# The FFN attention's normalization moved from VectorE to ScalarE, and the causal mask from a TensorE matmul to a ScalarE copy into the score banks

### What is the reference?

```python
q = q * cos + rotate_half(q) * sin
k = k * cos + rotate_half(k) * sin
k = jnp.repeat(k, HQ // HKV, axis=1)
v = jnp.repeat(v, HQ // HKV, axis=1)
scores = jnp.einsum('bhqd,bhkd->bhqk', q, k) / jnp.sqrt(jnp.float32(D))
causal = jnp.tril(jnp.ones((S, S), dtype=bool))
scores = jnp.where(causal, scores, jnp.float32(-1000000000.0))
attn = jax.nn.softmax(scores, axis=-1)
o = jnp.einsum('bhqk,bhkd->bhqd', attn, v).transpose(0, 2, 1, 3).reshape(B, S, HQ * D)
x = resid + o @ wo
```

### Which lines change?

ACT now multiplies the exponentials by the inverted sums, in four instructions of 128x128 for a group (one for each head), where DVE used one of 128x512. ACT also copies the causal table into a score bank once its exponentials are read, and PE's four score matmuls accumulate onto that; PE's mask matmul and its bf16 table are gone. ACT's order of work becomes exp 0, normalize 0, exp 1, ..., and DVE inverts the sums of group 0 ahead of the maximum of group 1.

```diff
--- before.py
+++ after.py
@@ -131,7 +131,6 @@
         col = {k: tab[:, a:b] for k, (a, b) in COLS.items()}
         ident = col["ident"]
         before16 = sb("before16", [P, P], BF16)
-        causal16 = sb("causal16", [P, P], BF16)
         ident16 = sb("ident16", [P, P], BF16)
         ones16 = sb("ones16", [P, P], BF16)
         gates = sb("gates", [P, 3])
@@ -383,7 +382,6 @@
                 nc.vector.tensor_copy(before16[:], col["before"]).then_inc(xs["cast"], 1)
-                nc.vector.tensor_copy(causal16[:], col["causal"]).then_inc(xs["cast"], 1)
                 nc.vector.tensor_copy(ident16[:], ident).then_inc(xs["cast"], 1)
...
@@ -723,19 +721,14 @@
             def pe_scores(pe, b, u, g):
 
                 pe.wait_ge(fs["rope"], 5 * b + g + 2)
-                if g >= 2:
-                    pe.wait_ge(fs["exp"], 16 * b + 4 * (g - 1))
-                elif later(b):
-                    pe.wait_ge(fs["exp"], 16 * b - 8 + 4 * (g + 1))
-                nc.tensor.matmul(s_b[g % 2].rearrange("p (h s) -> p h s", h=GQ), ident16[:],
-                                 causal16[:].unsqueeze(1).to_broadcast([P, GQ, S]), start=True, stop=False)
+                pe.wait_ge(fs["masked"], 4 * b + g + 1)
                 for j in range(GQ):
                     last = nc.tensor.matmul(s_b[g % 2][:, j * S:(j + 1) * S], q_t[:, u, g * GQ + j], k_t[:, u, g],
-                                            start=False, stop=(j == GQ - 1))
+                                            start=False, stop=(j == GQ - 1), skip_group_check=True)
                 last.then_inc(fs["s"], 1)
 
             def pe_probs_transpose(pe, b, g):
-                pe.wait_ge(fs["norm"], 4 * b + g + 1)
+                pe.wait_ge(fs["norm"], 16 * b + 4 * g + 4)
                 if g or later(b):
                     pe.wait_ge(fs["pt"], 4 * b + g)
                 for j in range(GQ):
@@ -810,14 +803,29 @@
 
             def act_exp(act, b, g):
                 act.wait_ge(fs["max"], 4 * b + g + 1)
-                if g >= 2:
-                    act.wait_ge(fs["norm"], 4 * b + g - 1)
-                elif later(b):
-                    act.wait_ge(fs["norm"], 4 * b + g - 1)
+                if g >= 2 or later(b):
+                    act.wait_ge(fs["norm"], 16 * b + 4 * g - 4)
                 for j in range(GQ):
                     nc.scalar.activation(pr[:, g % 2, j], s_b[g % 2][:, j * S:(j + 1) * S], ACT.Exp,
                                          bias=negmax[:, g % 2, j:j + 1], accum_out=sums[:, g % 2, j:j + 1]
                                          ).then_inc(fs["exp"], 1)
+
+            def act_normalize(act, b, g):
+                act.wait_ge(fs["rinv"], 4 * b + g + 1)
+                if g or later(b):
+                    act.wait_ge(fs["ptp"], 4 * b + g)
+                for j in range(GQ):
+                    nc.scalar.activation(pn[:, j], pr[:, g % 2, j], ACT.Copy, scale=rsums[:, j:j + 1]
+                                         ).then_inc(fs["norm"], 1)
+
+            def act_mask(g):
+                nc.scalar.copy(s_b[g % 2].rearrange("p (h s) -> p h s", h=GQ),
+                               col["causal"].unsqueeze(1).to_broadcast([P, GQ, S])).then_inc(fs["masked"], 1)
+
+            def act_mask_again(act, b, g):
+
+                act.wait_ge(fs["exp"], 16 * b + 4 * g + 4)
+                act_mask(g)
 
             def act_probs(act, b, g):
                 act.wait_ge(fs["ptp"], 4 * b + g + 1)
@@ -869,16 +877,11 @@
                 nc.vector.tensor_reduce(negmax[:, g % 2], s_b[g % 2].rearrange("p (h s) -> p h s", h=GQ), AX.X, ALU.max,
                                         negate=True).then_inc(fs["max"], 1)
 
-            def dve_normalize(dve, b, g):
+            def dve_reciprocals(dve, b, g):
                 dve.wait_ge(fs["exp"], 16 * b + 4 * g + 4)
                 if g or later(b):
-                    dve.wait_ge(fs["norm"], 4 * b + g)
+                    dve.wait_ge(fs["norm"], 16 * b + 4 * g)
                 nc.vector.reciprocal(rsums[:], sums[:, g % 2]).then_inc(fs["rinv"], 1)
-                dve.wait_ge(fs["rinv"], 4 * b + g + 1)
-                if g or later(b):
-                    dve.wait_ge(fs["ptp"], 4 * b + g)
-                nc.vector.tensor_tensor(pn[:], pr[:, g % 2], rsums[:].unsqueeze(2).to_broadcast([P, GQ, S]), ALU.mult
-                                        ).then_inc(fs["norm"], 1)
 
             def dve_residual(dve, b):
                 R = 7 * b
@@ -1306,29 +1309,41 @@
                     if prep:
                         act_head_transpose(act, b + 1)
                     act_exp(act, b, 0)
+                    act_normalize(act, b, 0)
                     act_exp(act, b, 1)
                     if prep:
                         act_values(act, b + 1, 1 - u)
                     act_probs(act, b, 0)
+                    act_mask_again(act, b, 0)
+                    act_normalize(act, b, 1)
+                    act_mask_again(act, b, 1)
                     if route:
                         act_router_transpose(act, b - 1)
                     act_exp(act, b, 2)
                     act_weighed(act, b, 0)
                     act_probs(act, b, 1)
+                    act_normalize(act, b, 2)
                     if route:
                         act_route(act, b - 1)
                     act_weighed(act, b, 1)
                     act_probs(act, b, 2)
                     last = isinstance(b, int) and b == NB - 1
                     act_exp(act, b, 3)
+                    act_normalize(act, b, 3)
+                    if not last:
+                        act_mask_again(act, b, 2)
                     act_weighed(act, b, 2)
                     if last:
                         act_shared_gate(act, 0)
                     act_probs(act, b, 3)
                     if last:
                         act_shared_gate(act, 1)
+                    if not last:
+                        act_mask_again(act, b, 3)
                     act_weighed(act, b, 3)
 
+                act_mask(0)
+                act_mask(1)
                 act_head_transpose(act, 0)
                 act_values(act, 0, 0)
                 body(0, 0, route=False)
@@ -1400,25 +1415,25 @@
                     dve_max(dve, b, 0)
                     if route:
                         dve_residual(dve, b - 1)
+                    dve_reciprocals(dve, b, 0)
                     dve_max(dve, b, 1)
-                    dve_normalize(dve, b, 0)
                     if prep:
                         dve_rotate(dve, b + 1, 0)
                     if route:
                         dve_rms(dve, b - 1, 1 - u)
-                    dve_normalize(dve, b, 1)
+                    dve_reciprocals(dve, b, 1)
                     if prep:
                         dve_rotate(dve, b + 1, 1)
                     dve_max(dve, b, 2)
                     if route:
                         dve_router_max(dve, b - 1)
-                    dve_normalize(dve, b, 2)
+                    dve_reciprocals(dve, b, 2)
                     if prep:
                         dve_rotate(dve, b + 1, 2)
                     dve_max(dve, b, 3)
                     if route:
                         dve_choose(dve, b - 1)
-                    dve_normalize(dve, b, 3)
+                    dve_reciprocals(dve, b, 3)
                     if prep:
                         dve_rotate(dve, b + 1, 3)
                     if head:
```

More of the change, by code:

```diff
@@ L393, in _ @@
                 nc.vector.tensor_tensor(tgx[:], tanhs[:, 0:1], gates[:, 2:3], ALU.mult).then_inc(xs["cast"], 1)
-                dve.wait_ge(xs["cast"], 6)
+                dve.wait_ge(xs["cast"], 5)
                 for h in range(XH):
@@ L504, in _ @@
             def _(pe):
-                pe.wait_ge(xs["cast"], 6)
+                pe.wait_ge(xs["cast"], 5)
                 transpose_values(pe, 0, 0)
@@ L669, in build @@
             fs = {n: sem("f_" + n) for n in (
-                "wo", "init", "pool_init", "zr", "htp", "ht", "proj", "cs", "rope", "v", "s", "max", "exp", "rinv",
+                "wo", "init", "pool_init", "zr", "htp", "ht", "proj", "cs", "rope", "v", "masked", "s", "max", "exp", "rinv",
                 "norm", "ptp", "pt", "otp", "ot", "y", "resid", "rstd", "xn", "rtp", "rt", "logit", "rmax", "rexp",
```

### What does the profiler show before the change?

One profiled execution on the slowest core, in us unless ns is written; L12 is line 12 of the kernel. 1 busy time (PEld: TensorE's weight loads), 2 busy tenths in 40 slices (PEclk: granted clock), 3 DMA queues, 4 the chain that ended last, 5 costly groups with the idle time before them and its releaser, 6 DMA issues.

```text
span 984.2 us, 19671 instructions
## 1 busy us (share of the span) xinstructions
PE 852.1 (87%) x5733; PEld 629.8 (64%) x5733; DVE 692.1 (70%) x1563; ACT 376.8 (38%) x1176; POOL 503.8 (51%) x679
## 2 busy tenths in 40 slices
PE   0699999995699999999999999999997899999930
PEld 0244444442688888878888888888775677777720
DVE  5477777774578899888889888889844354334337
ACT  1133333332034434344434344434344345545420
POOL 7444444410222665555665555665545366666654
PEclk9999999998799999999999999999989799999975
DMA  7766666660930111011111011111312744444446
GB/s 214 188 180 171 168 169 170 160 198 20 315 110 7 39 44 39 33 43 43 43 43 38 32 43 43 43 44 38 109 44 100 217 140 133 131 119 121 124 164 272
DMA packets 77833, 107.07 MB, mean 109 GB/s; under 512 B 11206, under 2 KB 60621, under 8 KB 77520
## 3 DMA queue, kind: packets, MB, share of 16 engines
q1 hardware_dynamic: 61248, 74.14, 26.6%
q0 software_dynamic: 10560, 24.80, 7.2%
q10 hardware_dynamic: 5968, 7.42, 2.4%
HBM read 62.73 MB, written 47.77 MB: 112 GB/s over the span
## 4 chain that ended last, share of the span: by engine, by line
PE 25%; DVE 22%; issue 13%; POOL 10%; DMA 3%; ACT 1%; POOLq 0%; DVEq 0%; SPq 0%; ACTq 0%
PE banks L719 8%; DVE r_sin L858 7%; POOL y_rows L1586 5%; PE banks L760 4%; PE banks L749 3%; DVE r_cos L858 3%; PE banks L1276 2%; PE banks L733 2%; POOL x_rows L1002 2%; DVE zr L843 1%; DVE prod L945 1%; POOL tick_p L616 1%; DMA y_rows<-y_out,wkv_sb 1%; PE banks L742 1%; DMA wkv_sb<-x_rows 1%
## 5 line engine op out<-in xcount | busy, mean ns | idle before, releaser
L977 POOL TENSOR_TENSOR gu<-r_cos,r_sin 128x512 f32<-128x512 f32 x80 | 102.1, 1276 | 169.6 <-DVE r_sin L858 169.4
L719 PE MATMUL banks<-h_t,wq_sb 128*128 128x128 f32 x1024 | 127.5, 278 | 11.9 <-DVE r_sin L858 11.8
L719 PEld LDWEIGHTS banks<-h_t,wq_sb 128*128 128x128 f32 x1024 | 120.6, 192 | 24.0 <-DVE r_sin L858 16.2
L326 DVE TENSOR_REDUCE negmax<-banks 128x2 f32<-128x512 f32 x128 | 84.6, 684 | 52.8 <-PE banks L445 51.0
L548 ACT ACTIVATE probs<-banks 128x1024 f32<-128x1024 f32 x64 | 65.5, 1023 | 135.8 <-PE banks L480 135.8
L760 PE MATMUL banks<-wo_sb,gu 128*128 128x256 f32 x512 | 117.1, 382 | 0.0
L1586 POOL DMA_INDIRECT y_rows<-y_out,wkv_sb x96 | 95.9, 999 | 41.0 <-POOL tick_p L616 36.1
L858 DVE TENSOR_TENSOR r_sin<-banks,tab 64x512 f32<-64x512 f32 x160 | 110.2, 689 | 5.0
L818 ACT ACTIVATE pr<-banks,fnegmax 128x128 f32<-128x128 f32 x256 | 90.4, 368 | 38.4 <-DVE fnegmax L869 38.4
L1276 PE MATMUL banks<-gu,xt_t 128*128 x384 | 103.9, 394 | 0.4
L760 PEld LDWEIGHTS banks<-wo_sb,gu 128*128 128x128 f32 x512 | 94.8, 190 | 11.8 <-ACT gu L832 0.2
(11 more groups left out here) (175 smaller groups left out, 1637.8 us busy)
## 6 DMA issues: line engine op xcount, KB each, us to landing
wkv_sb<-x_rows SPq DMA_DIRECT2D x96, 129.0 KB, 2.2
x_rows<-blank SPq DMA_DIRECT2D x32, 258.0 KB, 4.6
gu<-y_rows SPq DMA_DIRECT2D x16, 512.0 KB, 11.1
q_stack<-q_dram SPq DMA_DIRECT2D x32, 192.0 KB, 3.7
k_stack<-k_dram SPq DMA_DIRECT2D x32, 192.0 KB, 3.9
dn<-in_wed SPq DMA_DIRECT2D x1, 4096.0 KB, 23.9
k_dram<-k_parts SPq DMA_DIRECT2D x48, 64.0 KB
q_dram<-q_parts SPq DMA_DIRECT2D x48, 64.0 KB
```

Source lines behind the costliest of these rows:

```text
L326: nc.vector.tensor_reduce(negmax[:, :, h:h + 1].rearrange("p t a -> p (t a)"), sc_b[h % 2].rearrange("p (t l) -> p t l", t=2), AX.X, ALU.m ...
L719: last = nc.tensor.matmul(pj_b[c % 2][:, j * S:(j + 1) * S], w[:, t, at:at + D], h_t[:, t], start=(t == 0), stop=(t == KT - 1))
L977: nc.gpsimd.tensor_tensor(dst.rearrange("p h s -> p (h s)"), r_cos[:], r_sin[:], ALU.add).then_inc(fs["rope"], 1)
```

### How long did it take before?

| | |
|---|---|
| time, median of 3 runs | 987.01 us (985.53 to 987.13) |
| profiled execution | 986.04 us, span 984.2 us |
| PE / PEld busy in the span | 852.1 us (87%) / 629.8 us (64%) |
| DVE busy | 692.1 us (70%) |
| ACT busy | 376.8 us (38%) |
| POOL busy | 503.8 us (51%) |
| chain that ended last | PE 25%, DVE 22%, issue 13%, POOL 10%, DMA 3%, ACT 1% |

### Did it help?

Faster: a run takes 0.5% less time than it did.

The changed kernel takes 982.06 us (median of 6, 978.16 to 984.44) against 986.88 us for the kernel before (median of 6): a ratio of 0.995, with a 95% interval of 0.9929 to 0.9971. It is faster by 4.8 us; the forecast was 10 us.

A forecast was written before the change was run, and what follows sets the result against it. PE's order was taken to set the end. Up to 1.6 us saved less 0.9 us of waits nets 0.7 us by 15 batches, less about 1 us in the last: about 10 us faster, 977 us, range 963 to 990.

The forecast's parts named there:

- PE's order sets the end, and the mask matmuls are 0.85 us a batch: FFN attention: PE's order bounds each batch; dropping four mask matmuls of 0.21 us saves PE 0.85 us a batch.
- DVE's multiply of 0.69 us is gone ahead of the rotation, so most of PE's 0.91 us of waiting goes: Next batch's projections, waiting for a DVE rotation to free their bank: most of PE's 0.91 us wait a batch goes.
- Together up to 1.6 us a batch: PE in the attention: mask matmuls and shorter rotation wait together save up to 1.6 us a batch, some 24 us.
- Normalizing takes longer on ACT, about 1.15 us, and PE will wait at later transposes, 0.9 us a batch: Transposes after the first: ACT's four-piece normalization takes about 1.15 us against DVE's 0.69, costing PE 0.9 us a batch.
- 1 us is lost in the last batch: Last batch: it has no projections to hide the longer path, so 1 us or so is lost.
- The strongest way to slower is that ACT's order costs more than the 1.6 us saved: ACT's normalize, mask copy, evacuate order delays PE 0.5 us at each of four groups: 993 us; chance of slower 0.18.

### Why the direction was right and the gain half of the forecast

**Main cause.** Two things were moved to ACT, and as the change was written only one of them pays. (The stage handles 16 batches, and the time of a batch is its mean period in the trace; a group is one key head with its four query heads; weighing multiplies its probabilities by the values; the transposed rows are the next batch's input to the projections.) With the normalization alone on ACT the time fell to 978.1 us, 0.9935 (0.9915 to 0.9955) of the kernel before, and a batch from 29.52 to 29.08 us. With the mask alone on ACT a batch took 29.53 us and the time was 0.9992 (0.9974 to 1.0011) of before: no gain at all. Both together took 29.23 us and 982.1 us, 0.995 (0.9929 to 0.9971) of before, as one of the mask copies made PE wait 0.54 us longer in each batch for an evacuation behind it. With that copy put one place later in ACT's order, a batch took 28.70 us and the time was 974.0 us, 0.9883 (0.9863 to 0.9902) of before. So the mask's move is worth 0.38 us a batch (29.08 to 28.70) once the normalization is off DVE and the copy stands out of the way, and gained nothing in the other two pairs.

**"PE's order sets the end, and the mask matmuls are 0.85 us a batch": half wrong.** PE did lose that time (0.87 us), but the kernel before was held by a loop through DVE, with ACT's exponentials in it: from 300 to 670 us DVE waited 1.6 us for PE, and 17.3 us for the exponentials. PE's mask matmuls stood where it would have waited. With only these moved, PE's listed waits grew from 9.3 to 14.2 us in the same stretch, DVE still waited only 2.3 us for PE, and the period stayed. Even with the normalization off DVE, leaving the mask out altogether gained 0.34 of its 0.87 us. So the direction came out right by the normalization. For the mask's part, more than half of the saving counted, that was luck: as written it made a batch 0.15 us longer than the normalization alone (29.23 against 29.08 us). The busy shares of 98% on PE and 90% on DVE did not tell this; that DVE had next to no waits for PE did, and the trace of the kernel before already showed it. On the Trainium skill's reading ("Perfetto Trace Analysis", section "Identifying the Most-Contended Engine": busy share for DVE, weight loads and not matmuls for PE) DVE would have been the engine to name, with 26.2 of 29 us against 23.9 us of loads. The runs agree: work taken off DVE alone gained 0.44 us a batch, work taken off PE alone nothing.

**"DVE's multiply of 0.69 us is gone ahead of the rotation, so most of PE's 0.91 us of waiting goes": right.** From the transpose of group 0 to the next projection PE took 0.61 us less on average, and as much with the normalization alone moved. This is what the change gained.

**"Together up to 1.6 us a batch": right as PE's account, 1.58 us,** but its two parts are not worth the same: the 0.61 us came with the normalization alone, and the 0.87 us of mask matmuls gave nothing alone.

**"Normalizing takes longer on ACT, about 1.15 us, and PE will wait at later transposes, 0.9 us a batch": the mis-sized term.** This is the step that failed by its size. A group took 1.28 us, and what came back was 1.33 us a batch. Only part of it lies at the transposes: 0.37 us around that of group 2, and 0.16 us ahead of the weighing of group 1. The largest piece, 0.54 us, is ahead of the output projection: there the evacuation of group 2, early enough in the kernel before, stood behind the last normalization and a mask copy that nobody needed until the next batch. Another 0.21 us came where a mask matmul had covered ACT's copy of the transposed rows, and 0.05 us at the end of the output projection. The forecast counted ACT's time but did not walk its order to each wait of PE. So 1.58 less 1.33 gives 0.25 us by the intervals of ten batches (0.29 us by the period of eleven), where 1.6 less 0.9 had given 0.7.

**"1 us is lost in the last batch": wrong, and small.** From ACT's copy of the last batch's rows, which comes while the batch before is still in its attention, to the first expert matmul the changed kernel took 1.0 us less. Up to that matmul it gained 4.6 us in the profiled executions, beside 4.8 us by the medians.

**"The strongest way to slower is that ACT's order costs more than the 1.6 us saved": the right mechanism.** It took 1.33 of 1.58 us, though not 0.5 us at each of four groups. What stays open is the 0.5 us or so around the weighing of group 1, where two evacuations and the normalization share ACT. It is not the mask copies: without any mask these intervals were 0.6 us longer than before, and with the mask on PE and the normalization on ACT 0.16 us, which suggests that PE waits there mostly because it comes earlier. No run changed ACT's order at this place.

### What carries over to other kernels?

Before crediting work taken off an engine, look whether its partner ever waits for it: an engine with a high busy share for which its partner does not wait may have its waits filled with work, as PE had here, and taking that work off then gains nothing. Work moved onto a half-idle in-order engine costs what stands behind it, so follow each wait of the leading engine back through the new order, and put what is needed last (here a mask for the next batch) behind what is needed first. A change of two parts should be run as each part alone: here one part was worth 0.44 us a batch, the other nothing, together they gave 0.29, and with one copy in another place 0.82.

### What did the hardware show that was not expected?

ACT's scaled copy of 128x128 from SBUF to SBUF took 404 ns on average, while the same operation out of PSUM (the copies of the transposed rows) took 364 ns, so that a group of four ended 1.28 us after its start, not the 1.15 us worked out from copies out of PSUM. The Trainium skill ("Perfetto Trace Analysis", section "Optimizing Scalar/DVE Operations") gives ScalarE a larger access cost per instruction on SBUF (about 93 ns) than on PSUM (about 51 ns), as engine-busy times, with the profiled latency about twice that. The 40 ns here have the sign of that difference; its size they do not settle, since 42 ns is the difference of the busy times and doubled it would be 84 ns. No run changed the source of one copy alone, so that the source is the reason is not shown.
